# Half-height matmuls in the set-up of a cross-attention kernel, and twelve of sixteen input tiles prepared inside the attention steps

### Which function is being tuned?

```python
x = x + tanh(g_xattn) * xattn(layernorm(x), ctx, ctx, ind, Wq, Wk, Wv, Wo)
x = x + tanh(g_ffn) * ffn(layernorm(x), wr, br, w1, b1, w2, b2)

# xattn, per batch
Q, K, V = (q @ Wq), (k @ Wk), (v @ Wv)          # split into 16 heads of 64
probs = softmax(Q @ K^T / sqrt(64)) * ind       # 1024 x 77 per head
out = concat_heads(probs @ V) @ Wo

# ffn
expert = argmax(x @ wr + br)                    # one of 8 per token
out = gelu(x @ w1[expert] + b1[expert]) @ w2[expert] + b2[expert]
```

### What does the change do?

The fold and VW no longer use block-diagonal operands. A pair of heads is two matmuls, one on rows 0 to 63 and one on rows 64 to 127, issued in turn, into two PSUM banks. The keys are stored as they come (no zeroed block-diagonal buffer), the values are scaled by way of the context ahead of them, and the heads of a pair now lie in two halves of the 1280 columns (five chunks of 128 each), so VW is cut into five pairs of banks: two in the set-up, two in step 0, one in step 1. The evacuations of the set-up are shared out anew between ScalarE and VectorE. Only four tiles of x are normalised and turned in the set-up; the other twelve are normalised by GpSimd and turned by TensorE inside steps 1 to 13, with their statistics in steps 0 and 2. GpSimd scales the probabilities in two halves, each with a signal of its own. TensorE runs eleven matmuls on a constant at the start, nine of them before its first input is there, and the casts of the first expert weights are spread over the steps anew.

```diff
+    assert KCH == 5
+    VWQ = [[(0, 0), (0, 1)], [(0, 2), (0, 3)], [(0, 4), (1, 4)], [(1, 0), (1, 1)], [(1, 2), (1, 3)]]
...
+        VW_SET = 2
+        VW_STEPS = {0: [(2, ps[4], ps[5]), (3, ps[6], ps[7])], 1: [(4, ps[6], ps[7])]}
+        VW_LATE = 2 * (len(VWQ) - VW_SET)
...
+        HIGH_AT = {1: (0, 0, 2), 2: (0, 1, 2), 3: (1, 0, 1), 4: (2, 0, 2), 5: (2, 1, 2), 6: (3, 0, 1)}
+        LOW_AT = {2: (0, 0, 2), 3: (0, 1, 2), 4: (1, 0, 1), 5: (2, 0, 2), 6: (2, 1, 2), 7: (3, 0, 1)}
...
-        fills = [("ctxT", 0, "D")]
-        fills += [("k", g, "D") for g in range(NB)]
-        fills += [("wqT", g, "A") for g in range(4)]
-        fills += [("b1", 0, "A")]
-        fills += [("a", (b, k, g), "D") for b in range(B) for k in range(DK) for g in range(NB)]
-        fills += [("v", g, "D") for g in range(NB)]
-        fills += [("x", g, "D") for g in range(T // 2)]
-        fills += [("vw", (b, i), "D") for b in range(B - 1) for i in range(KC // 2)]
+        X0 = T // 4
+        XLAG = 1
+        XRING = 2
+        GROUPS = [(0, X0), (X0, T // 2), (T // 2, T)]
+        BY_POOL = X0 // 2
+        DEVIATED = {0: 1, 2: 2}
+        SHIFTED = {1: 1, 3: 2}
+
+        def x_turned(t):
+            u = t - XLAG
...
+        fills = [("ctxT", 0, "D", 0)]
+        fills += [("k", g, "A", 1 + g) for g in range(NB)]
+        fills += [("wqT", g, "AD"[g % 2], 4 + g) for g in range(4)]
+        fills += [("a", (k, g, j), "D", ((k * NB + g) * 2 + j) % 8)
+                  for k in range(DK) for g in range(NB) for j in range(2)]
+        fills += [("v", g, "A", 4 + g) for g in range(NB)]
+        fills += [("b1", 0, "A", 7), ("x", 0, "D", 0)]
+        fills += [("vw", (0, j), "D", 4 + j) for j in range(2)]
+        fills += [("x", 1, "D", 6)]
+        fills += [("vw", (1, j), "D", (7, 3)[j]) for j in range(2)]
...
+                    sp.dma_start(xa[:, n0:n1, b, :], xv[:, n0:n1, b, :]).then_inc(ld_x[i], 16)
+            load_x(0, 0, 2)
...
+            load_x(1, 2, 4)
+            load_x(2, 4, 8)
...
-                    pv = probs[:, par, 0:HK].rearrange("p (h k) -> p h k", h=H)
-                    pool.tensor_tensor(pv, pv, rz[:, par, :].unsqueeze(2).to_broadcast([P, H, KEYS]),
-                                       ALU.mult).then_inc(s_nm, 1)
+                    for j in range(2):
+                        pv = probs[:, par, j * HALF:j * HALF + PAIRS * KEYS].rearrange("p (h k) -> p h k", h=PAIRS)
+                        pool.tensor_tensor(pv, pv, rz[:, par, j * PAIRS:(j + 1) * PAIRS].unsqueeze(2).to_broadcast(
+                            [P, PAIRS, KEYS]), ALU.mult).then_inc(s_nm, 1)
+                if s in DEVIATED:
+                    power(DEVIATED[s])
+                u = x_turned(s)
+                if u is not None:
+                    wait(pool, s_pt, NB * (u - XRING + XLAG + 1) if u >= XRING else 0)
+                    normal_x(X0 + u, xq[:, u % XRING, :])
...
+                                   ACT.Copy).then_inc(act_out, 1)
+                elif kind == "v":
+                    if arg == 0:
+                        act.wait_ge(vb_zero, 2)
+                    act.wait_ge(filled, n + 1)
+                    for to, of in v_parts(n):
+                        ins = act.activation(to, of, ACT.Copy)
+                    ins.then_inc(act_out, 1)
...
+                    act.wait_ge(ln1_nr, 1)
+                    for t in range(BY_POOL, X0):
                         act.activation(xn[:, t, :], xall[:, t, :], ACT.Identity, bias=nmr1[:, t:t + 1],
                                        scale=rstd1[:, t:t + 1]).then_inc(ln1_xn, 1)
...
                     act.wait_ge(s_pt, NB * t + g + 1)
-                    act.activation(pth[:, t % 2, c0:c0 + n, :].rearrange("p c m -> p (c m)"),
-                                   PT[g][:, 0:n * P], ACT.Copy, scale=SC_P).then_inc(s_ph, 1)
+                    ins = act.activation(pth[:, t % 2, c0:c0 + n, :].rearrange("p c m -> p (c m)"),
+                                         PT[g][:, 0:n * P], ACT.Copy, scale=SC_P)
+                    u = x_turned(t)
+                    if g == NB - 1 and u is not None:
+                        ins = act.activation(x_place(u, xth), x_bank(), ACT.Copy)
...
+            def vw_pair(q, banks, done):
+                for at, (b, c) in enumerate(VWQ[q]):
+                    span = spans[c]
+                    for m, (a, o) in enumerate(span):
+                        for j in range(2):
+                            rows = slice(j * HD, (j + 1) * HD)
+                            ins = pe.matmul(banks[j][:, at * D:(at + 1) * D], vb[b][rows, a, OFF + o:OFF + o + P],
+                                            wo_s[rows, a, :], start=(m == 0), stop=(m == len(span) - 1))
+                            if at == 1 and m == len(span) - 1:
+                                ins.then_inc(done, 1)
+
+            def early_warm(count):
+                for _ in range(count):
+                    pe.matmul(ps[7][:, :], warm[:, 0:P], warm[:, :], start=True, stop=True)
+            pe.wait_ge(warmed, 1)
+            early_warm(9)
...
                 elif kind == "a":
-                    b, k, g = arg
-                    if n == of_kind["a"][0]:
-                        all_emptied(pe, "wqT")
-                        all_emptied(pe, "k")
-                    for i, a in enumerate(range(g * PPB, min((g + 1) * PPB, PAIRS))):
-                        ins = pe.matmul(bank[:, i * 2 * KEYS:(i + 1) * 2 * KEYS], wqT[:, a, k * P:(k + 1) * P],
-                                        kbd[:, a, b, :, :].rearrange("p j k -> p (j k)"), start=True, stop=True)
+                    k, g, j = arg
+                    if j == 0:
+                        continue
+                    hs = heads_of(g)
+                    if k == 0:
+                        emptied(pe, of_kind["k"][g])
+                        for m in range(hs.start // 2, (hs.stop + 1) // 2):
+                            emptied(pe, of_kind["wqT"][m])
+                    for a in range(hs.start, hs.stop):
+                        for h in range(2):
+                            rows = slice(h * HD, (h + 1) * HD)
+                            ins = pe.matmul(a_bank(n - 1 + h)[:, :, (a - hs.start) * KEYS:(a - hs.start + 1) * KEYS],
+                                            wqT[rows, a, k * P:(k + 1) * P], kT[rows, a, :, :], start=True, stop=True)
+                            if h == 0 and a == hs.stop - 1:
...
             def turned_probs(t):
-                pe.wait_ge(s_nm, t + 1)
                 for g, (c0, n) in enumerate(PTB):
+                    if g < 2:
+                        pe.wait_ge(s_nm, 2 * t + g + 1)
                     wait(pe, s_pl, NB * (t - 1) + g + 1)
                     for i in range(n):
                         c = c0 + i
                         ins = pe.transpose(PT[g][:, i * P:(i + 1) * P], probs[:, t % 2, c * P:(c + 1) * P],
                                            ident[:, :])
+                    u = x_turned(t)
+                    if g == NB - 1 and u is not None:
+                        pe.wait_ge(ln1_xf, BY_POOL + u + 1)
+                        for k in range(DK):
+                            ins = pe.transpose(x_bank()[:, k, :], xq[:, u % XRING, k * P:(k + 1) * P], ident[:, :])
...
+                for q, *banks in VW_STEPS.get(s, ()):
+                    if s == 1:
+                        pe.wait_ge(vw_lo, vw_number(q, 0))
+                    vw_pair(q, banks, vw_full)
...
+            dve.tensor_tensor(ctxV, ctxT[:, :, :],
+                              vsc[:, :, :].rearrange("p b k -> p (b k)").unsqueeze(1).to_broadcast([P, DK, B * KEYS]),
+                              ALU.mult).then_inc(ctxv_ok, 1)
...
+            def moments(t0, t1):
+                for t in range(t0, t1):
+                    dve.bn_stats(bst1[:, t, :], xall[:, t, :]).then_inc(ln1_st, 1)
...
             for i, n in enumerate(of_kind["a"]):
-                if i == 2:
+                if i == 6:
+                    dve.wait_ge(ld_x[0], 32)
+                    moments(*GROUPS[0])
+                    variances(0)
+                if i == 8:
                     shift(0)
-                if i == 5:
-                    statistics(1)
...
                 for g, (c0, n) in enumerate(PTB):
                     dve.wait_ge(s_ph, NB * t + g + 1)
-                    dve.scalar_tensor_tensor(ptl[:, t % 2, c0:c0 + n, :].rearrange("p c m -> p (c m)"),
-                                             PT[g][:, 0:n * P], SC_P,
-                                             pth[:, t % 2, c0:c0 + n, :].rearrange("p c m -> p (c m)"),
-                                             ALU.mult, ALU.subtract).then_inc(s_pl, 1)
+                    ins = dve.scalar_tensor_tensor(ptl[:, t % 2, c0:c0 + n, :].rearrange("p c m -> p (c m)"),
+                                                   PT[g][:, 0:n * P], SC_P,
+                                                   pth[:, t % 2, c0:c0 + n, :].rearrange("p c m -> p (c m)"),
```

(164 more changed lines are left out.)

143 lines of the change are left out of this document (50 added, 93 removed).

### What did one profiled run look like?

One profiled execution on the slowest core, in us unless ns is written; L12 is line 12 of the kernel. 1 busy time (PEld: TensorE's weight loads), 2 busy tenths in 40 slices (PEclk: granted clock), 3 DMA queues, 4 the chain that ended last, 5 costly groups with the idle time before them and its releaser, 6 DMA issues.

```text
span 345.5 us, 9316 instructions
## 1 busy us (share of the span) xinstructions
PE 319.0 (92%) x2925; PEld 254.7 (74%) x2925; DVE 260.4 (75%) x726; ACT 217.9 (63%) x850; POOL 158.7 (46%) x142
## 2 busy tenths in 40 slices
PE   3898998898999999999999769999999999999990
PEld 3797775666777778787888657777778888888860
DVE  2699853798989999999987738999984756667451
ACT  1367477999798988999960238777644444444420
POOL 8144011333545544544452512457874646455552
PEclk9999999999999999999999999999999999999997
DMA  5960160124131422324152455757334343423200
GB/s 179 361 238 1 14 232 0 46 108 139 38 148 40 146 72 114 106 80 159 42 167 77 175 137 170 221 194 209 130 108 135 139 166 119 160 105 138 83 12 0
DMA packets 26387, 42.40 MB, mean 123 GB/s; under 512 B 2985, under 2 KB 20613, under 8 KB 26213
## 3 DMA queue, kind: packets, MB, share of 16 engines
q1 hardware_dynamic: 20805, 34.69, 30.2%
q0 software_dynamic: 2016, 4.63, 3.8%
q10 hardware_dynamic: 3520, 2.49, 2.5%
HBM read 29.56 MB, written 6.34 MB: 104 GB/s over the span
## 4 chain that ended last, share of the span: by engine, by line
PE 70%; ACT 9%; DVE 9%; DMA 5%; issue 2%; POOL 2%; SPq 1%; ACTq 0%; DVEq 0%; POOLq 0%
PE ps L981 19%; PE ps L997 18%; PE ps L845 11%; PE ps L876 10%; ACT WALL L691 6%; PE ps L836 4%; DMA WALL<-in_x_dram 3%; PE ps L815 2%; PE ps L827 2%; PE ps L946 2%; DVE bst L1071 2%; ACT WALL L409 2%; ACT pth L675 1%; DVE WALL L1045 1%; PE ps L857 1%
## 5 line engine op out<-in xcount | busy, mean ns | idle before, releaser
L691 ACT ACTIVATE WALL<-ps,nb 128x77 f32<-128x77 f32 x256 | 79.1, 363 | 13.6 <-DVE nb L1183 13.6
L745 ACT ACTIVATE hid<-ps,b1c 128x128 f32<-128x128 f32 x184 | 52.6, 370 | 53.7 <-PE ps L981 53.5
L981 PE MATMUL ps<-fxh,WALL 128*128 128x128 f16 x528 | 81.8, 220 | 1.6 <-DVE fxl L1318 0.9
L611 POOL TENSOR_TENSOR hl<-hid,hh 128x1024 f16<-128x1024 f32 x22 | 46.8, 2125 | 55.4 <-DVE hh L1339 55.4
L997 PE MATMUL ps<-WALL,hh 128*128 x184 | 68.9, 380 | 0.0
L590 POOL TENSOR_TENSOR WALL<-WALL,rz 128x1232 f32<-128x1232 f32 x16 | 36.0, 2250 | 68.2 <-DVE rz L1214 68.2
L691 ACT ACTIVATION_READ_ACCUMULATOR WALL<-ps,nb 128x1 f32 x256 | 62.4, 245 | 0.0
L981 PEld LDWEIGHTS ps<-fxh,WALL 128*128 x528 | 49.1, 97 | 12.2 <-issue 4.5
L997 PE MATMUL ps<-WALL,hl 128*128 x184 | 49.9, 273 | 0.0
L876 PE MATMUL ps<-WALL,xth 128*128 128x462 f16 (+1 forms) x192 | 48.5, 336 | 0.4 <-ACT WALL L691 0.4
L416 DVE SCALAR_TENSOR_TENSOR WALL<-stage,WALL 128x1024 f16<-128x1024 f32 (+1 forms) x22 | 43.8, 1993 | 0.0
(11 more groups left out here) (148 smaller groups left out, 679.2 us busy)
## 6 DMA issues: line engine op xcount, KB each, us to landing
stage<-in_L_ffn_w_dram SPq DMA_DIRECT2D x16, 1024.0 KB, 5.3
w1c<-WALL SPq DMA_DIRECT2D x13, 512.0 KB, 3.3
rr<-rowbuf SPq DMA_DIRECT2D x23, 130.0 KB, 2.1
WALL<-in_x_dram SPq DMA_DIRECT2D x4, 512.0 KB, 11.1
xr<-in_x_dram ACTq DMA_DIRECT2D x16, 128.0 KB, 2.1
WALL<-in_L_xattn_Wq_dram SPq DMA_DIRECT2D x1, 1024.0 KB, 10.2
WALL<-in_L_xattn_Wv_dram SPq DMA_DIRECT2D x1, 1024.0 KB, 10.8
WALL<-in_L_xattn_Wo_dram SPq DMA_DIRECT2D x1, 1024.0 KB, 11.7
```

The costliest lines, as they stand in the source:

```text
L611: pool.tensor_tensor(hl[:, par, :, :], hid[:, par, :, :], hh[:, par, :, :], ALU.subtract).then_inc(f_hl, 1)
L691: ins = act.activation(probs[:, par, h * KEYS:(h + 1) * KEYS], S[g][:, (h - h0) * KEYS:(h - h0 + 1) * KEYS], ACT.Exp, bias=nb[:, h:h + 1], ...
L745: ins = act.activation(hid[:, par, cc, :], ps[2 + 2 * par + g][:, c * P:(c + 1) * P], ACT.Gelu, bias=b1c[:, bass.ds(e * FC + cc, 1)], scal ...
L981: ins = pe.matmul(dst, w, r[:, par, k, :], start=(k == 0 and i == 0), stop=(k == DK - 1 and i == 2))
```

### How long did it take before?

| | |
|---|---|
| median of 3 runs | 346.98 us (346.65 to 347.35) |
| profiled execution, its own time | 347.21 us |
| span in its trace | 345.5 us |
| TensorE matmul busy (PE) | 319.0 us, 92% |
| VectorE busy (DVE) | 260.4 us, 75% |
| ScalarE busy (ACT) | 217.9 us, 63% |
| GpSimd busy (POOL) | 158.7 us, 46% |

### What did the forecast say?

TensorE was taken to bind the set-up, with the later steps 8.16 us apart and TensorE busy throughout. Sum: 347 - 10.5 - 1 + 5.2 = 340.7 us; predicted 340.5 us, range 336.5 to 344.5 us.

### Faster or slower?

Run time went down by 0.83%.

The changed kernel took 343.93 us (median of four runs, 343.71 to 344.35) beside 347.14 us (346.65 to 347.35) for the kernel before: a ratio of 0.9917, with a 95% interval of 0.9904 to 0.9929. That is 3.2 us faster, where 6.5 us had been forecast. The profiled execution took 344.35 us, of which the trace covers 342.6 us.

The account below looks back on a forecast made before the run.

Parts of the forecast that it names:

- What bounds the set-up: Set-up: TensorE, working through its fills in order, from VW at 33.98 us straight into the first scores at 41.6 us.
- The size of the set-up gain: Set-up: 10.5 us less TensorE; turned tiles save 3.1 us, fold 8.6 to about 4.3, VW 7.6 to about 4.5.
- The condition in the forecast: Fold in the set-up: falls from 8.6 to about 4.3 us if row halves run side by side in separate banks.
- The rival: Halves do not overlap, VW grows, 3 us gained, steps lose 5 us: about 353 us; chance of slower 0.07.
- VW in steps 0 and 1: Steps 0 and 1: VW becomes shorter there too, by about 1 us.
- The warm-up: Start of the set-up: the warm-up matmuls buy little, since the weights of the keys come late; no size given.
- The price of one more tile in each step: Twelve steps: one more turned tile each, counted at 0.35 us a step, 4.2 us in all.
- The statistics in the steps: Step 2: the statistics of eight tiles cost 1 us.
- the gains alone: Whole kernel: 347 us less 10.5 us in the set-up and 1 us for VW in steps 0 and 1.

### Why was the prediction half right?

The main cause of the outcome: the set-up became 11.7 us shorter because two half-height matmuls run side by side on TensorE and twelve tiles of x left it; but of the 13.6 us by which the kernel led in step 1 (its lead: how much earlier the reciprocal of the softmax sums starts than before) 10.8 went in the steps behind it. In the traces 2.8 us were left, by the medians 3.2 (347.14 to 343.93 us). With all the half-height matmuls put on the same 64 rows the kernel took 354.55 us, 10.6 us more; with all the work on x taken out of the steps it took 336.41 us, 7.5 us less.

- **What bounds the set-up: right.** TensorE was said to work through its fills in order and to set the start of the first scores. It does in both kernels; the scores began at 41.42 us and now begin at 29.76.
- **The size of the set-up gain: nearly right, in part by luck.** 10.5 us were forecast and 11.7 measured. The fold fell from 8.6 to 4.9 us (4.3 forecast), VW in the set-up from 7.6 to 4.9 us in two pieces of 2.43 (4.5 forecast), the turned tiles from 4.1 to 1.3 us (1.0 forecast): together 9.2 us. Another 2.2 us are four waits of TensorE before (0.69, 0.69, 0.32 and 0.48 us, three of them for VectorE) that are gone and that the sum did not have. The condition in the forecast, that the halves overlap, is shown: on the same rows the fold takes 8.62 us. The rival, by which they do not, was put at 353 us, though its own terms add up to some 355 (VW longer by 3.1 us in each batch, 3 us gained, 5 us lost); that kernel took 354.55 us.
- **VW in steps 0 and 1: right in direction.** One us was forecast; the lead grew from 11.7 us at the first scores to 13.6 us in step 1. With all half-height matmuls on the same rows it hardly grew (3.0 to 3.1 us).
- **The warm-up: it agrees.** It was said to buy little, since the weights of the keys come late. The first matmuls on the keys took 2.10 us for 12 passes in place of 3.42, but the rest of them waited for their weights and began at 9.33 us in place of 9.63. No run takes the warm-up out.
- **The price of one more tile in each step: right.** 4.2 us were forecast for twelve. Without the statistics the kernel took 340.78 us, and without any work on x 336.41: 4.4 us. In a late step the turned tile adds 0.22 us on TensorE, and the step is 8.48 us long in place of 8.16.
- **The statistics in the steps: the first term that failed.** The sum gave them 1 us, for eight tiles in step 2, as VectorE's time in one step. With those of all twelve tiles left out the kernel took 340.78 us, so they cost 3.1 us. In fact 4.3 us of VectorE stand ahead of the reciprocal in step 2 (0.96 us for the first four tiles in step 1, 3.34 us for the eight); without them VectorE idled 2.7 us there, and with them the reciprocal starts 1.4 us later. Behind it GpSimd's power of 1.59 us stands ahead of the normalising that TensorE waits for. In step 5 another 1.2 us go: GpSimd starts to scatter a routed tile 2.76 us after its work before that, against 0.19 us without the statistics, and VectorE waits 0.68 us for GpSimd and TensorE 0.73 us for VectorE; the profile does not show what holds GpSimd. The fall of TensorE's clock in step 3 is the smaller part of what is lost by then. After the waits there it went to 0.83 (60 to 70 us) in the changed kernel, and the next product took 4.56 us in place of 3.27. But a kernel with the same statistics and the same waits, in which the two halves of the matmuls follow one another in groups, kept 1.00 there, led by only 0.6 us more at step 4, and took 343.88 us. My first explanation, that the one long piece does it, was not borne out: in portions of two tiles, spread over four steps with three more powers, the kernel took 345.12 us, 1.2 more. How the 3.1 us divide between VectorE and GpSimd is open; no run parts them.
- **The weight casts: the term that was missing.** The prediction did not speak of the new places of the casts. With the old places put back alone the kernel took 342.12 us, 1.8 less; without the work on x, 334.96 against 336.41 us, 1.5 less. ScalarE casts a whole piece in step 6 and TensorE waits 1.6 us for it at the router behind. The granted clock is 0.85 from 100 to 110 us, and 1.00 there with the old places; but it is 1.00 there with the new places too when the statistics are left out, so the casts alone do not make it fall.
- **What stays.** At least 1 us of lead goes in step 2 in every run that was made, also in the one without work on x and with the old casts (13.4 to 12.4 us). No run says why.

Taken away one after the other, the parts add up. With no work on x in the steps and the casts in their old places the kernel took 334.96 us, where the gains alone had been forecast to bring 335.5. The new places of the casts make it 336.41 us (1.45 us, forecast at nothing), the twelve tiles 340.78 us (4.4, forecast 4.2), the statistics 343.93 us (3.1, forecast 1). So 1.45 us for the casts, 0.17 for the tiles and 2.15 for the statistics, less 0.54 that the gains brought beyond the forecast, are the 3.23 us between the sum of 340.7 and the measured 343.93. The shares hold for this order: with all the work in place the casts cost 1.8 us, and they may share a part with the statistics, since the loss in step 5 and the fall of the clock near 100 us came only in kernels that had both.

The range of 336.5 to 344.5 us held the time, near its upper end: the gain was 3.2 us of the 6.5 us forecast.

### What carries over to other kernels?

Two matmuls of half height on different row halves, into different banks, run side by side: the fold took 4.95 us so and 8.62 us with all of them on the same rows, and a block-diagonal operand of zeros was not needed. In groups of two or three of one half and then of the other the fold was as fast (4.98 us), VW a fifth slower (2.96 us for a pair of banks in place of 2.43). Work that is moved from a stage with one full engine into a pipeline in which three engines are busy for 86% of the time or more was not hidden here (7.5 us for the work on x): price it on each of them, with what stands in line behind it, and look at every other piece that the same change moves. When a change has several parts, try each place of work by itself, and do not simply add up what each removal gives, since two parts may share one loss. Here the casts, a side part, took away about half as much as the whole change brought in.

### What was not expected of the hardware?

TensorE's clock fell after a few short waits in one kernel and not in another that had the same waits. In the changed kernel the turned probabilities and the turned tile in step 3 were held up by 0.80, 0.52 and 1.26 us between 58.1 and 62.2 us, the granted clock was 0.83 over 60 to 70 us, and the product behind took 4.56 us in place of 3.27. With the halves one after the other the waits were 0.79, 0.52 and 1.26 us, and the clock stayed at 1.00. A wait of 2.48 us just before 50 us passed in the changed kernel (1.00 over 50 to 60 us), and with the casts in their old places the same wait was followed by 0.83. Each of these is one profiled execution, and no run shows what decides.

The 154-column f32 pass of half height takes 135 ns when its neighbours share its rows (8.62 us / 64) and 77 ns when they do not (4.95 us / 64), so the overlap is 1.74-fold and not quite two; for VW's passes of 256 columns it is 1.88-fold (4.58 against 2.43 us). The Trainium skill, page TensorE: Matmul & The Clock Gate, section Why this matters for your kernels, says that a matmul on 32 rows takes as long by itself as one on 128 and that the gain is concurrency; the trace agrees for 64 rows, with 8.62 us here and 8.61 us for the full-height fold of the kernel before.
